# Adaptive-layernorm block: constant rows of a score stack by transfer, and a reordered preparation

### What is the reference?

```python
mod = (silu(c) @ wmod).reshape(2, 6, 1, 128)
sa, ca, ga, sb, cb, gb = (mod[:, i] for i in range(6))
h = layernorm(x) * (1 + ca) + sa
k, q, v = ((h @ W).reshape(2, 1024, 16, 8) for W in (Wk, Wq, Wv))
k = headnorm(k, kln_w, kln_b)
q = headnorm(q, qln_w, qln_b)
dot = einsum('bqhs,bkhs->bhqk', q, k) * scale
attn = softmax(where(causal, dot, -inf))
x = x + ga * (einsum('bhqk,bkhs->bqhs', attn, v).reshape(2, 1024, 128) @ Wo + bo)
h = layernorm(x) * (1 + cb) + sb
x = x + gb * moe(h)        # router, top 1 of 8 experts, capacity, two layers
```

### What was edited?

GpSimd no longer fills `stack[0]`; its constant rows come by four transfers from `spare`, as those of `stack[1]` do, issued after the loads. The flag's sums on VectorE move behind the second batch's token statistics, and its seven last operations from behind the splitting into parts to the place ahead of the second half's head norms. ScalarE's, TensorE's and VectorE's orders for the second batch change, its values use another PSUM tile, and between the two products of modulation rows TensorE makes seven products of the constant tile `warmth`; the second row product waits for a copy of the keys instead of the values' copies. The mask for the flagged path is made later.

```diff
 def stack_there(engine, b, half):
     engine.wait_ge(st_d[b][half], 16 * STACK_DMAS[b])
+    engine.wait_ge(k_st[b], 16 * 2 * (ROWS - TERMS))
     if b == 0:
         engine.wait_ge(st_g[half], 16 * ON_POOL)
-    else:
-        engine.wait_ge(k_st[1], 16 * 2 * (ROWS - TERMS))
 # SyncE, after the loads
+    def stack_fill(b):
+        for a in range(2):
+            for n in range(TERMS, ROWS):
+                sp.dma_start(stack[b][n:P:ROWS, a, :, :].rearrange("p h (r t) -> p (h r) t", t=512),
+                             spare[n:P:ROWS, a:a + 1, :].to_broadcast([P // ROWS, 2 * NP, 512])
+                             ).then_inc(k_st[b], 16)
+    sp.wait_ge(k_sp, 2)
+    stack_fill(0)
-    sp.wait_ge(k_st[0], 2)
 # GpSimd
-    nc.gpsimd.memset(stack[0][:, 1, :, :].rearrange("p h t -> p (h t)").bitcast(F32),
-                     BF16_ONES).then_inc(k_st[0], 1)
-    nc.gpsimd.memset(stack[0][:, 0, :, :].rearrange("p h t -> p (h t)").bitcast(F32), 0.0).then_inc(k_st[0], 1)
-    link(nc.gpsimd.memset(mask[:, :], 0.0))          # moved behind the third parts, with its select
 # ScalarE
+    act.wait_ge(c_bs, 1)                             # moved up from behind square(0, 3)
+    nc.scalar.activation(bsum[:, 4:6], bsum[:, 2:4], ACT.Sqrt).then_inc(c_bq, 1)
     head_std(0, 0)
     square(0, 3)
...
     second(2)
+    square(1, 2)
     second(3)
-    square(1, 2)
+    square(1, 3)
+    copy_v(1, (psN, psO[1]))
     head_std(1, 0)
-    square(1, 3)
-    copy_v(1, (psN, psM))
     head_std(1, 1)
 # VectorE: first batch
-    normalised(0)
-    ... (four splits into first and rest)
-    ... (flag: wait c_bs, seven operations on bsum, flag)
+    for n in range(3):
+        sums(0, n)
+    rstds(0, 0)
+    for n in range(2):
+        scaled(n)
+    sums(0, 3)
+    ... (flag: wait c_bs, seven operations on bsum, flag)
+    rstds(0, 1)
+    for n in range(2, 4):
+        scaled(n)
+    ... (four splits into first and rest)
 # VectorE: second batch
-    normalised(1)
+    for n in range(4):
+        sums(1, n)
+    dve.wait_ge(q_T, 4)
+    for half in range(2):
+        rstds(1, half)
+        for n in range(2 * half, 2 * half + 2):
+            scaled(n)
 # TensorE
+    turn_second(0)
     pe.wait_ge(q_n, 2)
     turn_qk(0)
+    turn_second(1)
...
+    pe.wait_ge(q_f, 3)
     for half in range(2):
-        pe.wait_ge(q_f, 3 + half)
-        project_v((psN, psM)[half], 4 * half).then_inc(v_mm, 1)
+        project_v((psN, psO[1])[half], 4 * half).then_inc(v_mm, 1)
 def modulation_rows(b):
     pe.wait_ge(c_sb, 1)
     if b:
-        pe.wait_ge(v_cp, 4)
+        pe.wait_ge(q_f, 4)
+        keep_warm(7, psM[:, :])
 # scores(0)
-        pe.wait_ge(v_cp, 3)
+        pe.wait_ge(v_cp, 4)
```

More of the change, by code:

```diff
@@ L27 @@
 SAFE = 64.0
-BF16_ONES = 1.0 + 0x3F80 / 2.0 ** 23
 def adaln_block(nc, x, Wk, Wq, Wv, Wo, bo, kln_w, kln_b, qln_w, qln_b,
@@ L447, in _ @@
                          b2.rearrange("e d -> (e d)").partition_broadcast(P)).then_inc(l_b2, 16)
[L448 to L453, removed]
+            stack_fill(1)
             for e in range(E):
@@ L558, in _ @@
             ins.then_inc(c_sb, 1)
-            link(nc.gpsimd.memset(mask[:, :], 0.0))
-            nc.gpsimd.affine_select(out=mask[:, T - P:T], in_=mask[:, T - P:T], compare_op=ALU.is_ge, fill=NEG,
-                                    base=0, pattern=[[-1, P]], channel_multiplier=1).then_inc(v_set, 1)
             def third_parts(half):
@@ L597, in mask_units @@
                 return sent
-            pool.wait_ge(k_st[0], 2)
             for half in range(2):
@@ L604, in _ @@
                     stack_part(pool, 0, half, a, 2, st_g[half])
+            link(nc.gpsimd.memset(mask[:, :], 0.0))
+            nc.gpsimd.affine_select(out=mask[:, T - P:T], in_=mask[:, T - P:T], compare_op=ALU.is_ge, fill=NEG,
+                                    base=0, pattern=[[-1, P]], channel_multiplier=1).then_inc(v_set, 1)
             for t in range(mask_units(), TT):
@@ L700, in _ @@
                 square(0, n)
+            act.wait_ge(c_bs, 1)
+            nc.scalar.activation(bsum[:, 4:6], bsum[:, 2:4], ACT.Sqrt).then_inc(c_bq, 1)
             head_std(0, 0)
             square(0, 3)
-            act.wait_ge(c_bs, 1)
-            nc.scalar.activation(bsum[:, 4:6], bsum[:, 2:4], ACT.Sqrt).then_inc(c_bq, 1)
             copy_v(0, psO)
@@ L826, in _ @@
             link(V.tensor_tensor(bprod[:, 3, :], lnb[:, 1, :], lnb[:, 3, :], ALU.mult))
[L827 to L831, removed]
             dve.wait_ge(n_std, 1)
@@ L864, in _ @@
             offsets()
+            V.tensor_tensor(bprod[:, 4:6, :], bprod[:, 1:3, :], bprod[:, 1:3, :], ALU.mult)
+            link(V.scalar_tensor_tensor(out=bprod[:, 0, :], in0=bprod[:, 0, :], scalar=-1.0,
+                                        in1=bprod[:, 0, :], op0=ALU.mult, op1=ALU.max))
+            V.tensor_reduce(bsum[:, 0:1], bprod[:, 0, :], AX.X, ALU.max)
+            V.tensor_reduce(bsum[:, 1:4], bprod[:, 3:6, :], AX.X, ALU.add).then_inc(c_bs, 1)
             def sums(b, n):
@@ L916, in _ @@
             V.tensor_scalar(flag[:, :], bsum[:, 6:7], 1.0, None, ALU.add).then_inc(c_fl, 1)
+            rstds(0, 1)
+            for n in range(2, 4):
+                scaled(n)
+            for n in range(4):
+                half, a = divmod(n, 2)
+                dve.wait_ge(q_f, n + 1)
+                first = parts[:, a, 0, 512 * half:512 * half + 512]
+                link(V.tensor_copy(first, qkf[:, a, :]))
+                V.tensor_tensor(rest[n], qkf[:, a, :], first, ALU.subtract).then_inc(q_r, 1)
             def split(n):
@@ L1341, in _, with turn_second @@
             keep_warm(8, psM[:, :])
-            for half in range(2):
+            def turn_second(half):
                 pe.wait_ge(n_p, half + 1)
```

### What does the profiler show before the change?

The page is one execution under the profiler, slowest core; times in us unless marked ns, Lnnn a source line. Parts: engine busy times, 40 slices in busy tenths (PEclk is TensorE's granted clock), DMA queues, the critical chain, the costliest instruction groups (busy, mean ns, idle before and its releaser), DMA issues.

```text
span 245.9 us, 7303 instructions
## 1 busy us (share of the span) xinstructions
PE 205.7 (84%) x2818; PEld 133.2 (54%) x2818; DVE 150.0 (61%) x531; ACT 176.2 (72%) x247; POOL 121.2 (49%) x199
## 2 busy tenths in 40 slices
PE   7399781489899999999599989999989638999970
PEld 2168660134543534443156567667756527999960
DVE  3998898781768487320013965755472556999860
ACT  2256574499988999999689989899989623444420
POOL 8907556066810515156546653263343210777783
PEclk9958997569999999999979999999999956999996
DMA  5500059983223565001112232233230052253332
GB/s 152 139 1 0 3 152 243 235 153 129 88 91 105 161 180 161 3 4 49 46 56 77 67 111 57 76 111 109 67 113 25 5 144 76 73 74 33 32 35 22
DMA packets 26973, 21.25 MB, mean 86 GB/s; under 512 B 2718, under 2 KB 25263, under 8 KB 26932
## 3 DMA queue, kind: packets, MB, share of 16 engines
q1 hardware_dynamic: 23924, 18.17, 27.0%
q0 software_dynamic: 3008, 2.54, 6.5%
HBM read 8.13 MB, written 5.34 MB: 55 GB/s over the span
## 4 chain that ended last, share of the span: by engine, by line
PE 60%; DVE 21%; ACT 9%; issue 5%; DMA 2%; POOL 1%; POOLq 1%; DVEq 0%; SPq 0%; ACTq 0%
PE psV L1467 22%; PE psS L1435 11%; ACT pbuf L734 8%; PE psS L1560 6%; PE psM L1613 3%; PE psS L1613 3%; PE psM L1501 2%; DVE silu L817 2%; PE psM L1506 2%; PE psS L1310 2%; PE psM L1511 2%; PE psM L1481 2%; DMA xt<-in_L_attn_x 2%; DVE var L869 1%; DVE qkn L879 1%
## 5 line engine op out<-in xcount | busy, mean ns | idle before, releaser
L734 ACT ACTIVATE pbuf<-psS 128x1024 f32<-128x1024 f32 x144 | 135.0, 1060 | 12.4 <-PE psS L1435 11.5
L587 POOL TENSOR_SCALAR_AFFINE_SELECT pbuf<-pbuf 128x256 f32<-128x256 f32 x128 | 53.8, 441 | 79.8 <-ACT pbuf L734 77.2
L1467 PE MATMUL psV<-pbuf,vz 128*18 128x128 f32 (+1 forms) x1760 | 78.5, 312 | 2.8 <-ACT pbuf L734 2.1
L1467 PEld LDWEIGHTS psV<-pbuf,vz 128*18 128x18 f32 x1760 | 45.5, 98 | 27.6 <-issue 16.1
L1435 PE MATMUL psS<-stack 64*128 64x256 bf16 (+3 forms) x480 | 49.9, 306 | 6.0 <-DVE qkn L879 3.0
L1435 PEld LDWEIGHTS psS<-stack 64*128 64x128 bf16 x480 | 17.4, 95 | 33.9 <-ACT pbuf L734 18.1
L611 POOL DMA_INDIRECT out<-sq,back x16 | 24.8, 1550 | 6.3 <-issue 3.8
L754 ACT ACTIVATE qkn<-psS,b1c 128x128 f32<-128x128 f32 x32 | 10.0, 364 | 16.5 <-PE psS L1560 16.4
L1024 DVE COPY ots<-psV 128x512 f32<-128x512 f32 x8 | 5.5, 690 | 24.8 <-PE psV L1467 24.8
L1560 PE MATMUL psS<-xeT,stack 128*128 128x128 f32 x128 | 18.5, 291 | 0.1
L573 POOL DMA_INDIRECT dispatched<-h,slot x14 | 13.8, 989 | 9.3 <-DVE slot L1147 5.7
(11 more groups left out here) (212 smaller groups left out, 287.2 us busy)
## 6 DMA issues: line engine op xcount, KB each, us to landing
stack<-parts SPq DMA_DIRECT2D x44, 128.0 KB, 2.6
stack<-in_L_ffn_w SPq DMA_DIRECT2D x32, 128.0 KB
dispatched<-zeros SPq DMA_DIRECT2D x8, 132.0 KB, 1.7
dispatched_last<-zeros SPq DMA_DIRECT2D x8, 132.0 KB, 1.9
xe<-dispatched SPq DMA_DIRECT2D x4, 264.0 KB, 4.2
xt<-in_L_attn_x SPq DMA_DIRECT2D x2, 512.0 KB, 4.1
stack<-spare SPq DMA_DIRECT2D x4, 256.0 KB, 6.3
out<-xt SPq DMA_DIRECT2D x3, 256.0 KB, 2.5
```

Source lines behind the costliest of these rows:

```text
L587: ins = nc.gpsimd.affine_select(out=v, in_=v, compare_op=ALU.is_ge, fill=0.0, base=0, pattern=[[0, 2], [1, P]], channel_multiplier=-1)
L734: nc.scalar.activation(pbuf[n % NPB][:, :, :], psS[(n + 2) % NPS][:, :, :], ACT.Exp).then_inc(s_exp, 1)
L1467: ins = T_.matmul(psV[r0:r0 + 2 * VW, c[0] * P:(c[0] + len(c)) * P], vz[:, b * NT + j, p // 4, p % 2 * 2 + g, z:z + 2 * VW], src[:, at[0]: ...
```

### How fast was the old version?

| what | before |
|---|---|
| time, median of 3 | 246.61 us |
| time of the profiled execution | 247.68 us |
| its span | 245.9 us |
| TensorE (PE) busy | 205.7 us, 84% |
| ScalarE (ACT) busy | 176.2 us, 72% |
| VectorE (DVE) busy | 150.0 us, 61% |
| GpSimd (POOL) busy | 121.2 us, 49% |
| mean granted TensorE clock | 0.922 |

### Faster or slower?

New time over old: 0.9514, so faster.

The changed kernel takes 235.34 us (median of 4, 233.86 to 236.16) beside 247.13 us for the kernel before on the same chip. The ratio is 0.9514 with a 95% interval of 0.9441 to 0.9587: 11.8 us less by the medians. The profiled execution took 234.84 us with a span of 233.1 us, where before it was 247.68 and 245.9.

A forecast was written before the change was run, and what follows sets the result against it. The prediction took the preparation, a serial chain of 48 us ahead of the first exponential, as what the change shortens: 5.0 + 0.4 + 2.9 - 0.5 + 0.8 = 8.6 us gained, so 238.0 us, 8 in 10 between 235.5 and 241.0.

The forecast's parts named there:

- main cause: Preparation, VectorE's 128x2 operation of 5.14 us: held up by GpSimd's fills, needs about 0.2 without them; 5.0 us gained.
- the start of the scores: TensorE's scores at 47.59 us, exponentials at 48.23: branch passed earlier and square roots taken together gain 0.8 us.
- the 144 units: Behind the preparation: they start when it ends and keep their own pace, so its gain should reach the end.
- TensorE's clock ahead of the first sums of squares: Stretch behind the held operation: clock nearer 1.00 than 0.54, but VectorE busy 6.65 of 7.50 us; some 0.4 us gained.
- The flag: VectorE's seven operations, 34.00 to 36.87 us: 2.9 us gone from the chain, 0.5 cost in their new place.
- The way to a slower end: As units begin: after TensorE's longer stack wait, clock stays half some 10 us longer, ending at 248.5 us; slower 0.03.

### Why was the prediction wrong in its size?

The prediction was 238.0 us, a gain of 8.6, with 235.5 as its low end; measured were 235.34, a gain of 11.8. Its direction and its main cause were right. Two steps of its sum failed, both behind the last head norms: the start of the scores, put at 0.8 us where the traces show 2.0, because it took a stand of TensorE for a wait for those norms; and the 144 units, which it let keep their own pace, put at nothing where the traces show 1.9.

**The main cause.** An operation of VectorE on 128x2 elements, early in the chain of work, took 5.14 us because GpSimd was filling tiles; with the two fills of 3.50 us gone it takes 0.17. The prediction put 5.0 us on it. In the traces everything behind it comes 4.99 us sooner. Two runs show it: with the fills replaced by transfers and nothing else changed, the kernel before went from 247.99 to 242.76 us; with two idle fills of the same size put back into the changed kernel, the operation took 5.00 us again and the time rose from 235.34 to 239.13. The Trainium skill, "SBUF — State Buffer", section "SBUF: two separate sides", says that GpSimd and VectorE share one pair of ports under an exclusive lock, held for a whole instruction, where VectorE's operation is in a mode that uses two ports, or reads two inputs from SBUF against a GpSimd operation that reads SBUF. The trace agrees that the small operation is blocked and not slowed in proportion. It differs in the length: with the idle fills the operation ended at 12.20 us, behind three further GpSimd operations, and not at 10.49, with the fill that it met (in the kernel before at 12.22, not at 9.56). That the ports are the reason, and that the operation is of such a kind, was not tried by a run; that GpSimd's work is the reason was.

**TensorE's clock ahead of the first sums of squares, put at 0.4 us.** The prediction expected a higher clock once TensorE no longer sits idle ahead of this stretch. With no idle stretch before it, TensorE had its full clock (1.00, that is 2.4 GHz) where it had 0.54, and its 16 query and key products took 3.69 us instead of 4.81. The gain in the chain was 0.2 us, with VectorE the busier engine there (6.52 of 7.50 us, TensorE 6.34): right in kind.

**The flag, put at 2.9 gained less 0.5.** VectorE's seven operations that work out the flag leave their place in the chain for an earlier one. The step from the end of the splits to the second batch's sums was 3.81 us before and 0.31 after: 3.5 gained, and 0.3 of the lead lost in the new place. The prediction counted the seven operations and not the read of the flag behind them, 0.8 us, which after the change lies behind other work. With the seven operations put back alone the kernel took 3.2 us more.

**The start of the scores, put at 0.8 us: a step that failed.** The prediction read the scores' start at 47.59 us as following the last norms, and took a little for "the branch passed earlier". But the trace of the kernel before has a gap that it did not read. TensorE's timeline before, with its second product of modulation rows (L1366) and the first score products (L1435):

```profile
42.04 2.04 PE L1366 MATMUL psM<-wm,silub 128*128 128x512 f32 x2 [5.91 <-ACT vz L673]
44.02 0.60 PE L1435 MATMUL psS<-stack 64*128 64x512 bf16 x1
47.59 1.04 PE L1435 MATMUL psS<-stack 64*128 64x512 bf16 x5 [2.96 <-DVE qkn L879]
```

and after:

```profile
34.27 1.02 PE L1368 MATMUL psM<-wm,silub 128*128 128x512 f32 x2
37.18 0.61 PE L1437 MATMUL psS<-stack 64*128 64x512 bf16 x6 [1.89 <-DMA stack<-parts]
```

Before, the first score product ran at 44.02, so its data were there; the second, which needs no more than the first, came 2.96 us after its end. The name given to the wait (the last norms, over at 46.74) cannot be the cause. Ahead of these products TensorE reads the flag and jumps over the products of the flagged case. In the changed kernel the row product in front of the jump runs at 34.27 instead of 42.04, and the stand falls into a time in which TensorE waits for the stack's transfers (until 37.05) anyway. The changed kernel's lead grows from 8.58 us at the end of the last norms to 10.62 at the first exponential: 2.0 us. Holding that row product back by 1.6 us in the changed kernel made TensorE stand for 5.95 us with all data there, and cost 6.4 us; freeing it alone in the kernel before gained 3.6 us (interval 1.4 to 4.5). So the cause of this share is shown: when TensorE passes that point.

The jump's own record, of the kernel before and then of the changed one (durations in ns, start in us), says more of the place:

```profile
L1536 PEldq COMPARE_BRANCH  x1: 353/353/353, 43.2 to 43.2; - x1
L1538 PEldq COMPARE_BRANCH  x1: 4368/4368/4368, 31.8 to 31.8; - x1
```

The stand is not gone in the changed kernel but hidden: the jump lasts from 31.79 to 36.16 us, and the transfers land 0.9 us later. With the row product held back the jump itself took 5.77 us. In the kernel before it took 0.35, and the stand came one score product behind it.

What TensorE stands for is argued, not shown: in each of the three stands that cost time one instruction packet of 16 KB came 2.4 to 3.4 us before TensorE went on (from 44.5 to 45.0 us in the kernel before, 40.0 to 40.5 with the fills replaced alone, 39.5 to 40.0 with the row product held); in the changed kernel it came from 32.5 to 33.0, within the jump. Such packets come throughout, 26 of them in each trace, so that one in each stand proves little. The Trainium skill, "Runtime: NRT & Kernel Launch", section "Instruction fetch mechanics", says that a taken branch whose target lies outside the pages at hand waits until a DMA has fetched the target's page, of 16 KiB. The trace agrees in part: the long jumps and the packets fit it, but in the kernel before a product behind the jump had run before the packet came. Why a stand is 2.96 us once and 5.95 another time no run settles; in the longer one the DMA engines were full (a share of 1.08 over 37 to 43 us).

**The units, put at nothing: the other step that failed.** They were to keep their old pace, and gave 1.9 us more, all between the 54th and the 87th exponential: 34.34 us before, 32.45 after. Before, ScalarE waits 1.87 us there, and the granted clock over 6 us is 0.72; after, it waits 1.28 at a clock of 1.00. ScalarE's timelines, before and after:

```profile
122.61 1.02 ACT L734 ACTIVATE pbuf<-psS 128x1024 f32<-128x1024 f32 x1 [1.87 <-PE psS L1435]
110.30 12.02 ACT L731 ACTIVATE pbuf<-psS 128x1024 f32<-128x1024 f32 x13 [1.28 <-PE psV L1469]
```

A jump of TensorE over flagged work lies there too; it took 1.56 us before and 0.44 after. In the other four traces with the changed order the stretch took 32.2 to 32.7 us and the jump 0.33 to 0.57. With the fills replaced alone, in the old order, they took 34.05 and 0.72 (clock again 0.72), with the row product freed alone 33.02 and 1.68 (clock 1.00). So each of the three slower traces has a longer jump, a fall of the clock, or both. Whether the order before it decides on them, or chance, stays open.

**The way to a slower end.** The prediction's was that TensorE waits longer for the stack and the clock stays at half as the units begin. TensorE did wait, from 35.3 to 37.2 us, but the clock over the first 6 us of units rose from 0.52 to 0.72. The seven products of the constant tile ahead of the row product have a share in that (0.58 without them), worth at most 0.8 us in the trace and nothing that the times can tell.

### What carries over to other kernels?

A tiny operation that takes microseconds on VectorE is a sign to look at GpSimd's timeline: put bulk fills into transfers, or where VectorE has nothing to do on the critical path. A jump can cost the engine that takes it microseconds, and a flag's read costs too; have the flag early, pass the jump while the engine waits for data anyway, and look for the jump's own record in the profile. When the profile names as releaser of a wait something that an earlier instruction of the same group did not need, the name is wrong and the gap is worth an experiment.

### What did the runs show of the hardware that was not expected?

- VectorE's operation on 128x2 elements was held for 5.0 us, to 12.20 us: through the rest of GpSimd's long fill (to 10.49) and three shorter operations behind it.
- TensorE stood for 2.96, 4.71 and 5.95 us behind a read of the flag and a jump, with its data there. The jump's own record is 0.35 us in the first two, where the stand lies behind it, and 5.77 us in the third; in the changed kernel it is 4.37 us and hidden.
- Reading the flag right behind its write cost VectorE 0.7 to 1.0 us to its next operation; with work between the write and the read there was a gap of 0.3 us.
